# The product of the attended tokens with W_V: four full-array products with a block-diagonal weight tile in place of eight of half the rows

### What does this kernel compute?

```python
h = _L0_tok_ref(x, ...)                       # dynamic convolution, (4, 4096, 64)
h = jnp.concatenate([cls_tok broadcast, h], axis=1)
h = h + _L0_attn_ref(_layernorm(h), W_Q, W_K, W_V)
h = h + _L0_ffn_ref(_layernorm(h), Wg, bg, W1, b1, W2, b2)

def _L0_attn_ref(x, W_Q, W_K, W_V):
    Q = xpos_rope(x @ W_Q); K = xpos_rope(x @ W_K, downscale=True)
    V = x @ W_V                               # W_V: 64 x 64
    ret = jnp.einsum('bnd,bmd->bnm', Q, K) * D[None]    # causal decay
    return jnp.einsum('bnm,bmv->bnv', ret, V)

def _L0_ffn_ref(x, Wg, bg, W1, b1, W2, b2):   # 8 experts of 128 hidden, best 2
    mask = one_hot(top_k(x @ Wg + bg, 2)).sum(-2)
    h = gelu(einsum('td,edh->teh', x, W1) + b1)
    return einsum('ted,te->td', einsum('teh,ehd->ted', h, W2) + b2, mask)
```

### What does the change do?

`wv_t` was W_V twice, on partitions 0 to 63 and again on 64 to 127, 64 columns wide. It is now 128 columns wide and block-diagonal: W_V in rows 0 to 63 of columns 0 to 63 and in rows 64 to 127 of columns 64 to 127, zeros elsewhere. A product of `at_mm` now takes all 128 rows of `at_sb` (both chunks of a pair) and gives 128 columns (chunk 2g, then 2g + 1), so a turn has four products with 128 columns streamed in place of eight with 64. The results of image b lie in bank b (before: those of chunk parity e lay in bank e), and `attended` reads them in an order of its own: runs of 64 values in `h1` and `h2` in place of runs of 128. `body_t` grows by 64 columns.

```diff
-K_QK, K_WV, K_CAUSAL, K_WG, K_BG, K_ORDER, K_BODY = 0, 128, 192, 320, 328, 336, 344
+K_QK, K_WV, K_CAUSAL, K_WG, K_BG, K_ORDER, K_BODY = 0, 128, 256, 384, 392, 400, 408
...
-        qk_t, wv_t = body_t[:, K_QK:K_QK + 2 * D], body_t[:, K_WV:K_WV + D]
+        qk_t, wv_t = body_t[:, K_QK:K_QK + 2 * D], body_t[:, K_WV:K_WV + 2 * D]
...
                 for g in range(CPT // 2):
                     for b in range(2):
-                        col = NT // 2 + (2 * g + b) * D
-                        for e in range(2):
-                            half = slice(D * e, D * e + D)
-                            last = pe.matmul(mb[:, e, col:col + D], at_sb[half, b, g * C:g * C + C], wv_t[half, :],
-                                             start=True, stop=True)
+                        col = NT // 2 + 2 * g * D
+                        last = pe.matmul(mb[:, b, col:col + 2 * D], at_sb[:, b, g * C:g * C + C], wv_t,
+                                         start=True, stop=True)
                 last.then_inc(at_ps, 1)
...
-                dst, src = (h[t % 3].rearrange("p (g e b) d -> p e g (b d)", e=2, b=2) for h in (h2, h1))
-                dve.tensor_tensor(dst, src, mb[:, 0:2, NT // 2:].rearrange("p e (g k) -> p e g k", k=2 * D), ALU.add)\
+                dst, src = (h[t % 3].rearrange("p (c b) d -> p b c d", b=2) for h in (h2, h1))
+                dve.tensor_tensor(dst, src, mb[:, 0:2, NT // 2:].rearrange("p b (c d) -> p b c d", d=D), ALU.add)\
                    .then_inc(h2_done, 1)
...
-    body[:, K_WV:K_WV + D] = np.concatenate([wv, wv], axis=0)
+    body[0:D, K_WV:K_WV + D] = wv
+    body[D:P, K_WV + D:K_WV + 2 * D] = wv
```

More of the change, by code:

```diff
@@ L614, in at_mm @@
                 if t == 0:
-                    pe.matmul(mb[:, 0, NT // 2:NT // 2 + D], at_sb[0:D, 0, 0:C], wv_t[0:D, :], start=True, stop=True)\
+                    pe.matmul(mb[:, 0, NT // 2:NT // 2 + D], at_sb[0:D, 0, 0:C], wv_t[0:D, 0:D], start=True, stop=True)\
                       .then_inc(at_ps, 1)
```

### Where does the old version spend its time?

How to read it: one execution, slowest core, us unless ns; L and a number is a source line. 1 busy time by engine, 2 the same in 40 slices (tenths; PEclk the granted TensorE clock), 3 DMA queues, 4 the chain that set the end, 5 groups by cost and what they waited for, 6 DMA issues and landing times.

```text
span 505.8 us, 8722 instructions
## 1 busy us (share of the span) xinstructions
PE 454.0 (90%) x3206; PEld 280.6 (55%) x3206; DVE 376.2 (74%) x735; ACT 292.2 (58%) x601; POOL 211.8 (42%) x159
## 2 busy tenths in 40 slices
PE   4589469526999999999999999999999999999996
PEld 0235257324666666666666666666666666665552
DVE  0279487758798989898989898989898976555400
ACT  2322134203767676767676767676767676765663
POOL 1010225396465656464646464646464632001000
PEclk9999856855999999999999999999999999999999
DMA  8798001010211111211111212121210101010111
GB/s 293 219 420 250 11 1 65 1 64 0 67 22 65 23 64 23 65 22 65 22 66 21 66 21 65 23 66 21 66 22 2 21 2 22 1 23 0 22 21 22
DMA packets 26326, 29.56 MB, mean 58 GB/s; under 512 B 22284, under 2 KB 22668, under 8 KB 25644
## 3 DMA queue, kind: packets, MB, share of 16 engines
q1 hardware_dynamic: 25852, 28.71, 18.2%
q10 hardware_dynamic: 432, 0.30, 0.2%
HBM read 24.22 MB, written 4.79 MB: 57 GB/s over the span
## 4 chain that ended last, share of the span: by engine, by line
PE 86%; DVE 5%; POOL 3%; DMA 2%; issue 1%; ACT 1%; SPq 0%; DVEq 0%; POOLq 0%; ACTq 0%
PE yb L658 24%; PE zb L642 14%; PE zb L643 12%; PE mb L500 5%; PE mb L541 4%; PE mb L567 4%; PE mb L518 3%; PE mb L535 3%; PE mb L623 3%; PE mb L598 3%; POOL h L278 2%; PE mb L582 2%; PE mb L607 2%; PE mb L671 1%; PE mb L691 1%
## 5 line engine op out<-in xcount | busy, mean ns | idle before, releaser
L278 POOL TENSOR_TENSOR h<-h,prod 128x512 f32<-128x512 f32 x98 | 139.2, 1420 | 121.8 <-DVE prod L885 113.0
L378 ACT ACTIVATE hid<-zb 128x512 f32<-128x512 f32 (+1 forms) x264 | 140.5, 589 | 59.6 <-PE zb L643 58.4
L658 PE MATMUL yb<-hid,w_t 128*64 128x512 f32 (+1 forms) x528 | 126.4, 600 | 0.0
L642 PE MATMUL zb<-f_t,w_hi 128*128 128x512 f32 (+1 forms) x264 | 114.1, 432 | 0.6 <-ACT hid L378 0.6
L643 PE MATMUL zb<-f_t,w_lo 128*128 128x512 f32 (+1 forms) x264 | 104.1, 394 | 0.0
L270 POOL TENSOR_TENSOR st<-st,neghalf 128x8 f32<-128x8 f32 (+1 forms) x34 | 54.4, 1602 | 106.0 <-DVE st L859 106.0
L885 DVE TENSOR_TENSOR prod<-xt,wd 128x768 f32<-128x768 f32 x96 | 92.0, 992 | 0.6 <-DMA wd<-wdd 0.6
L642 PEld LDWEIGHTS zb<-f_t,w_hi 128*128 128x128 f32 x264 | 50.7, 192 | 27.2 <-issue 15.0
L658 PEld LDWEIGHTS yb<-hid,w_t 128*64 128x64 f32 x528 | 34.7, 138 | 55.4 <-issue 48.8
L643 PEld LDWEIGHTS zb<-f_t,w_lo 128*128 128x128 f32 x264 | 51.1, 193 | 6.5
L369 ACT ACTIVATE f_t<-mb 64x512 fp32r<-64x512 f32 (+1 forms) x33 | 19.2, 581 | 33.8 <-PE mb L500 29.6
(11 more groups left out here) (119 smaller groups left out, 655.5 us busy)
## 6 DMA issues: line engine op xcount, KB each, us to landing
xt<-xs SPq DMA_DIRECT2D x16, 792.0 KB, 4.3
out<-o_t SPq DMA_DIRECT2D x32, 128.0 KB
ximg<-x SPq DMA_DIRECT2D x2, 1024.0 KB, 7.0
ximg<-x SPq DMA_DIRECT2D x1, 2048.0 KB, 8.5
cos_t<-tabcos SPq DMA_DIRECT2D x1, 1792.0 KB, 13.9
sin_t<-tabsin SPq DMA_DIRECT2D x1, 1792.0 KB, 17.5
wd<-wdd SPq DMA_DIRECT2D x8, 144.0 KB, 3.2
wdd<-wsb SPq DMA_DIRECT2D x4, 144.0 KB
```

What stands on the lines that cost most here:

```text
L278: pool.tensor_tensor(acc, prod[:, 0] if a == 1 else acc, prod[:, a], ALU.add).then_inc(pool_sum, 1)
L378: act.activation(hid[:, s % 8, 0:w], zb[h % 3][:, 0:w], ACT.Gelu).then_inc(hid_sb, 1)
L642: pe.matmul(z[:, 0:w], w1_hi[:, we], f1_t[f % 2][:, cols], start=True, stop=False)
L658: last = pe.matmul(y[D * b:D * b + D, 0:w], w2_t[:, e * D:e * D + D], hid[:, (nb * e + b) % 8, 0:w], start=False, stop=e == E - 1)
```

### What were the times without the change?

| | before |
|---|---|
| measured time, median of 3 (lowest to highest) | 507.82 us (507.15 to 508.61) |
| the profiled execution: its time / its span | 507.75 us / 505.8 us |
| busy: PE / PE weight loads / VectorE / ScalarE / GpSimd | 90% / 55% / 74% / 58% / 42% |
| share of PE in the chain that ended last | 86% |
| mean granted TensorE clock | 0.944 (0.9 or more in each slice from the tenth of 40 on) |
| PE, line 623 (`at_mm`), share of the chain | 3% |

### Did it help?

New time over old: 0.9975, so close to no change.

| | before | after |
|---|---|---|
| measured time, median of 15 (lowest to highest) | 507.82 us (506.54 to 508.61) | 506.47 us (505.39 to 507.64) |
| ratio to before, 95% interval | | 0.9975 (0.9965 to 0.9984) |
| span of the profiled execution | 505.8 us | 504.8 us |

The account below looks back on a forecast made before the run. The prediction took TensorE to bound the steady turns. Savings in the `at_mm` group and the step out of it, likeliest 0.24 us together, over fourteen turns give 3.4 us: 504.4 us forecast, range 502.6 to 507.6 us.

Parts of the forecast that it names:

- What TensorE is spared: In `at_mm`, 0.05 to 0.16 us a turn; in the expert product behind it, 0.1 to 0.2; together 0.15 to 0.36.
- a weight load that isn't hidden: At the change from half-row tiles to full array, behind `at_mm`: lengthens the expert product; removing it saves 0.1 to 0.2 us.
- That all of TensorE's time there counts in full: Steady turns, about 25.2 us each: every piece of the chain is TensorE's, so its saving, likeliest 0.24 us, counts whole.
- That VectorE had time to spare: At VectorE's 688 ns add: it waits 2.0 us for TensorE each time, so its shorter runs should not show.
- The strongest way to the other side: In `at_mm`: unhidden full-array fp32 weight loads, some 190 ns a record, group 1.5 us, time 513 us; chance of slower 0.06.

### Why was the prediction wrong?

The main cause: in the eleven steady turns the change saved TensorE 0.34 us each and the kernel nothing, since another loop of waits set the period at 25.2 us before as after. In it `xm`, VectorE's subtraction of the mean behind the add of the attended tokens, is held until the third of GpSimd's tap adds (which sum the convolution of a later turn) is done; with that add cut short the period was TensorE's own, 24.92 us without the change and 24.58 with it.

The measured 506.47 us lies in the forecast range of 502.6 to 507.6 us, but that range reached nearly up to the kernel before (507.82), and the forecast put 3.4 us into turns of which eleven gave nothing.

- **What TensorE is spared, forecast as 0.15 to 0.36 us a turn, likeliest 0.24: right in kind, and 0.34 in size.** In the last two full turns the products with W_V (`at_mm`) fell from 1.04 to 0.89 us and the expert product behind it from 0.43 to 0.23. The eight fp32 records of the four new products, two for each, with 128 x 128 weights and 128 columns take 111 ns each, as the transposes' 110 ns had suggested, and the product behind a full-array group has no gap before it, as it has none behind transposes. The Trainium skill, "TensorEngine Tiling (Array Packing)", section "Key Properties", says that changing the tiling mode drains TensorE. The trace agrees with that: the 0.20 us went when `at_mm` took the mode of its neighbours. Whether a weight load that isn't hidden filled it, as the prediction had it, no run took apart.
- **That all of TensorE's time there counts in full: wrong, and this is the step that failed.** It rested on a chain of waits that was all TensorE in the steady turns. A chain names the engine that was last at each step; it doesn't say that a second loop isn't as long. The transposes of line 541 gave it away before the change: 1.12 us at 321.69 us, 0.87 in the last turns. `kr`, which the second four of them read, was ready on VectorE at 322.11 us, and the group ended 0.71 us behind that, both before and after (321.99 and 322.70). TensorE was already waiting there 0.25 us a turn, inside a piece that the chain calls its own. After the change it waits 0.59 us a turn at this group and the transposes ahead of it: the 0.34 us saved had turned into waiting.
- **That VectorE had time to spare, since it idles 2.0 us for each `at_mm`: wrong.** Its add in the new order took 688 ns as before, so the shorter runs cost nothing, and the idle time was real; but behind it stands an operation that doesn't end sooner when it starts sooner. `xm` reads two operands from SBUF while GpSimd does three tap adds; it ended 0.55 us after the third of them in both kernels, having taken 1.43 us before and 1.59 after in most of the steady turns, against 0.69 with no such add. The reduction ahead of it, with one SBUF operand, took 0.69 us in the midst of the same adds, and so did the add that reads one operand from PSUM. The Trainium skill, "SBUF — State Buffer", section "Who interferes with whom", says that a VectorE instruction with two SBUF inputs contends with a GpSimd instruction that reads SBUF, and that "Issue order, not op shape, decides who blocks." The traces agree on both: with one product left out `xm` started 0.02 us behind the third add and took 1.82 us; with two left out it started 0.20 us ahead of it and took 0.69, whereupon the add took 1.64 in place of 1.29. `z2tok`, later in the loop, is held in the same way by another add (1.37 us against 0.68); no run freed it alone, so what it is worth stays open.
- **What shows the loop.** With the third add cut to one value a partition, so that `xm` isn't held, the kernel with the change took 499.31 us and the one without it 504.39: 5.08 us apart, near the 14 x 0.34 = 4.8 us of turns whose TensorE time counts, and the periods are 24.58 and 24.92 us, those of the last turns. With one product of `at_mm` made twice, or one left out, 0.22 us of TensorE more or less, the steady period stayed (25.20 and 25.18 us) while `xm` took 1.36 or 1.82 us.
- **The strongest way to the other side, weight loads of the full-array products that aren't hidden, 190 ns a record and 513 us: did not happen.** The records took 111 ns.

The rest, from the start of the add of the attended tokens (line 974) in the two traces: the change is 0.33 us ahead at 135.64 us, 0.22 us at 412.85, 0.90 us at 462.01. So the steady turns gave nothing and the last two periods 0.68 us. What the change gives ahead of the first steady turn is not settled: with half-row products that start fell at 135.97 and 136.22 us in two traces, with four full-array products, or five, at 135.43, 135.44 and 135.64 in three, but the granted clock in the head differs too (from 60 to 75 us it was 0.50 before and 0.59 after), and no run took the head apart. (On the page before, the slices with PE busy for 90% and the clock at 0.9 or more begin at 126 us, with the eleventh of 40, and not with the tenth.)

### What carries over to other kernels?

Before a saving on the busiest engine is multiplied by the turns, look for a second loop of the same period: a group of that engine that takes longer in the steady turns than in turns where another engine has stopped (here 1.12 against 0.87 us) already waits in them. An operation that takes twice its time in some places, and whose end keeps one distance from the end of another engine's operation, is being held and not working; here an earlier start gave nothing, and with the other engine's operation cut short a turn fell from 25.18 to 24.58 us. Where a group of tiled matmuls stands between full-array ones, count the step out of it as well, here more than what the group itself saved.

### What did the runs show of the hardware?

- Where VectorE and GpSimd hold each other up, time moves in steps. With one product left out (0.22 us less) the period stayed at 25.18 us; with two left out (0.45 us less in the group) VectorE's operation came ahead of GpSimd's third add, the other engine was held, and the period went to 24.93.
- fp32 products with 128 x 128 weights and 128 columns ran at 111 ns a record, against 65 ns for a record of 64 x 128 weights and 64 columns: half the records saved only 0.15 us of 1.04.
